# Attentions over keys: the next pair's transposes and projections moved behind the outputs and the first value products

## The chip, the cores and the metric

The kernel runs on one core of one Trainium2 chip. The metric is the device time of one execution in microseconds; lower is better. A kernel is compared with another by the median of several runs on the same chip.

## The reference, cut to what matters

A small transformer without training: 64 sequences of 64 tokens, width 128, float32. Four layers, each a cross-attention to a context (64 keys for every sequence) and a feed-forward part, both added to x:

```python
x = x + L0_xattn(layernorm(x), ctx);  x = x + L0_ffn(layernorm(x))
x = x + L1_xattn(layernorm(x), ctx);  x = x + L1_ffn(layernorm(x))
x = x + L2_xattn(layernorm(x), ctx);  x = x + L2_ffn(layernorm(x))
x = x + L3_xattn(layernorm(x), ctx);  x = x + L3_ffn(layernorm(x))
```

The change is in the code of three of the attentions, L1 to L3, with 16 heads of 8 columns each:

```python
q, k, v = x @ Wq + bq, ctx @ Wk + bk, ctx @ Wv + bv      # in 16 heads of 8
scores  = einsum('bhqd,bhkd->bhqk', q, k) / sqrt(8)
probs   = softmax(scores)        # L1, L3: over the keys; L2: over the queries
heads   = einsum('bhqk,bhkd->bhqd', probs, v)
out     = heads (L1)   or   heads @ Wo + bo (L2, L3)
```

L1 masks keys as well. L1 and L3 are the attentions over keys; L2 is the one over queries.

## The kernel before, in words

The 4096 tokens lie in 32 tiles of 128, two sequences to a tile. Each layer part is a stage with a barrier behind it: the wide attention of L0, its experts, then `narrow_attention` for L1 (`attn1`), an fp8 product, `narrow_attention` for L2 (`attn2`), experts, `narrow_attention` for L3 (`attn3`), experts. Here the stage of L1 is called the first attention, that of L2 the second and that of L3 the third.

`narrow_attention` (L655) works on duos, pairs of tiles, 16 in all. Each engine runs its own list of steps (`pipelined`, L113): in step s every engine handles duo p = s-1 (its projections), b = s-2 (scores, values, exponentials), c = s-3 (transposes of probabilities and value products) and, over keys, f = s-4 (normalised heads, output projection, residual). The first four steps and the last four are written out; the twelve between are a loop unrolled by four. So an attention over keys has steps 0 to 19; p exists in steps 1 to 16, c in 3 to 18 and f in 4 to 19. The order on an engine is the order in which its body lists the parts; engines meet through semaphores alone, and an engine that waits holds up all that stands behind.

TensorE, over keys, in a step (L1145): the scores of b (L1034; in the first attention also the mask, L1030); in the third attention the transposes of f's heads (`heads_back`, L1041); the transposes of the next x (`x_back`, L1051); the transposes of the first tile's probabilities (`probs_back`, L1063); in the third attention f's outputs (`outputs`, L1072); the projections of p (`project`: of the context, L1090, then of x, L1091); the first value products (`attend(c, 0)`, L1126); the second transposes (L1063); the values of b (`values`, L1108); the second value products (L1126). `keep_warm` (L642) is matmuls without a use: four in step 1 behind the projections, four in step 2 behind the values, and over queries three in each step behind the values.

ScalarE, over keys (L942): the copy of the transposed heads (L948, third attention only), of the transposed x into x_t (L951), the two copies of the first transposed probabilities (L963), the projections into col_t (L971) and row_t (L973), the next xhat (L981), the two copies of the second transposed probabilities (L963), the values into v_bd (L995), the two exponentials (L1002).

What these wait for: `project` for the copy of x_t; col_t for `project`; `values` for row_t, since both use bank 6; `attend(c, 0)` for the copies of the probabilities and, because the heads share a bank, for VectorE to have taken f's heads (first attention) or added f's outputs to x (third); the exponentials for VectorE's subtraction of the maxima.

VectorE, over keys (L891): it takes f's heads (L907, L909) and adds them (L915) or, in the third attention, the outputs (L854), takes the statistics (L928), the maxima of b's scores (L848) and subtracts them (L876). Ahead of step 16 it computes the norms of the first half of the tiles (`before_tail`, L931). GpSimd (POOL) spreads col_t over the banks' row groups (L772), which the next scores need, and prepares the residual (L759). SyncE (SP) loads the context four duos ahead.

Of the kernel before, what the change touches and what calls it, by code (L numbers as in the profile page):

```python
# [637 lines left out]
def keep_warm(core, bank, n):  # L638

    moving = core.w["minus_huge"][:, 0:8].rearrange("p t k -> p (t k)")  # L640
    for _ in range(n):
        core.nc.tensor.matmul(bank[:], core.w["route_lower"][:], moving, start=True, stop=True)  # L642


DUOS = TILES // 2
# [9 lines left out]
def narrow_attention(core, name, over_keys, masked_keys, later=(), early=True):  # L655

    nc, w, args = core.nc, core.w, core.args
    hd = D // HEADS
    scale = hd ** -0.5
    projects = name != "attn1"  # L660
# [5 lines left out]
    with ExitStack() as stack:  # L666
# [5 lines left out]
        x_t = sb("x_t", [P, 2 * P])  # L672
# [26 lines left out]
        xhat_ready, xt_made, xt_taken = sem("xhat_ready"), sem("xt_made"), sem("xt_taken")  # L699
# [9 lines left out]
        s_bank = core.bank[0:4]  # L709
        pt_bank = core.bank[4:6]  # L710
        p_bank = core.bank[6]
# [6 lines left out]
        with nc.Block() as block:  # L718
# [218 lines left out]
            @block.scalar  # L937
            def _(act):
                arrived(core, act, name)
                act.wait_ge(norm_ready, 1)  # L940

                def body(s):  # L942
                    f, a, c, b, p = stages(s)
                    if s.i is None and s.off == 3:
                        act.wait_ge(norm_ready, 2)
                    if f.inside(DUOS) and projects and over_keys:
                        act.wait_ge(ht_made, f.at(1, 1))
                        nc.scalar.copy(heads_t[:].rearrange(flat), h_bank[:, 0:256]).then_inc(ht_taken, 1)  # L948
                    if p.inside(DUOS):
                        act.wait_ge(xt_made, p.at(1, 1))  # L950
                        nc.scalar.copy(x_t[:], p_bank[:, 0:256]).then_inc(xt_taken, 1)  # L951
                    if a.inside(DUOS) and not over_keys:
                        act.wait_ge(headed, a.at(1, 1))
                        if a.past(1):
                            act.wait_ge(made_y, a.at(1, 0))
                        nc.scalar.copy(heads_t[:].rearrange("p t g q -> p (t g q)"), h_bank[:]).then_inc(ht_taken, 1)

                    def take_probs(t):
                        for n in range(2):
                            act.wait_ge(pt_made, c.at(4, 2 * t + n + 1))  # L960
                            if n == 0 and c.past(1):
                                act.wait_ge(headed, c.at(2, -1 + t))
                            nc.scalar.copy(probs_t[t][:, 4 * n:4 * n + 4].rearrange("p f q -> p (f q)"), pt_bank[n][:]  # L963
                                           ).then_inc(pt_taken, 1)
                    if c.inside(DUOS) and over_keys:
                        take_probs(0)
                    if p.inside(DUOS):
                        act.wait_ge(projected, p.at(1, 1))
                        if p.past(2):
                            act.wait_ge(scored, p.at(1, -1))  # L970
                        nc.scalar.activation(col_t[p.parity][:], p_bank[:, 256:512], ACT.Identity, bias=w[col_b][:, 0:1]  # L971
                                             ).then_inc(qk_taken, 1)
                        nc.scalar.activation(row_t[p.parity][:].rearrange(flat), p_bank[:, 0:256], ACT.Identity,  # L973
                                             bias=w[row_b][:, 0:1]).then_inc(qk_taken, 1)
                    if s.inside(DUOS):
                        if s.past(2):
                            act.wait_ge(xt_made, s.at(1, -1))
                        for t in range(2):
                            at = s.at(2, t)
                            one = slice(at, at + 1) if isinstance(at, int) else bass.ds(at, 1)  # L980
                            ins = nc.scalar.activation(xhat[s.parity][:, t], tile_of(core.x, s, 2, t), ACT.Identity,  # L981
                                                       bias=shift[:, one], scale=core.rstd[:, one])
                        ins.then_inc(xhat_ready, 1)
                    if c.inside(DUOS) and over_keys:
                        take_probs(1)
                    if b.inside(DUOS):
                        if over_keys:
                            act.wait_ge(v_made, b.at(1, 1))
                            if b.past(2):
                                act.wait_ge(headed, b.at(2, -2))  # L990
                            else:
                                act.wait_ge(zeroed, 6)
                            for h2 in range(2):
                                rows = slice(SEQ * h2, SEQ * h2 + SEQ)
                                ins = nc.scalar.copy(  # L995
                                    v_bd[b.parity][rows, :, :, :, h2, 0:hd].rearrange("p t b f d -> p (t b f) d"),
                                    p_bank[rows, 0:256].rearrange("p (n d) -> p n d", d=hd))
                            ins.then_inc(v_taken, 1)
                        act.wait_ge(shifted, b.at(1, 1))
                        for t in range(2):  # L1000
                            part = probs[b.parity][:, t].rearrange("p h k -> p (h k)")
                            nc.scalar.activation(part, part, ACT.Exp, scale=scale).then_inc(exped, 1)  # L1002
                pipelined(act, DUOS, LAG, body, 4)

            @block.tensor
            def _(pe):
# [31 lines left out]
                def heads_back(u):  # L1038
                    pe.wait_ge(normed, u.at(1, 1))
                    for t in range(2):  # L1040
                        ins = nc.tensor.transpose(h_bank[:, t * P:(t + 1) * P], heads[:, t], w["ident"][:])  # L1041
                    ins.then_inc(ht_made, 1)
# [11 lines left out]
                def probs_back(u, t):  # L1054
                    pe.wait_ge(exped, u.at(2, 1 + t))
                    for n in range(2):
                        if t == 1:
                            pe.wait_ge(pt_taken, u.at(4, 1 + n))
                        elif u.past(1):
                            pe.wait_ge(pt_taken, u.at(4, -1 + n))  # L1060
                        for g in range(4):
                            f = 4 * n + g
                            ins = nc.tensor.transpose(pt_bank[n][:, g * P:g * P + P],  # L1063
                                                      probs[u.parity][:, t, 2 * f:2 * f + 2].rearrange("p h k -> p (h k)"),
                                                      w["ident"][:])
                        ins.then_inc(pt_made, 1)
# [78 lines left out]
                def body(s):  # L1145
                    f, a, c, b, p = stages(s)
                    if b.inside(DUOS):
                        scores(b)
                    if f.inside(DUOS) and over_keys and projects:
                        heads_back(f)  # L1150
                    if p.inside(DUOS):
                        x_back(p)
                    if c.inside(DUOS) and over_keys:
                        probs_back(c, 0)
                    if f.inside(DUOS) and projects and over_keys:
                        outputs(f)
                    if a.inside(DUOS) and not over_keys:
                        attend_over_queries(a)
                    if p.inside(DUOS):
                        project(p)  # L1160
                    if a.inside(DUOS) and not over_keys:
                        outputs(a)
                    if s.i is None and s.off == 1:
                        keep_warm(core, s_bank[3], 4)
                    if c.inside(DUOS) and over_keys:
                        attend(c, 0)
                        probs_back(c, 1)
                    if b.inside(DUOS):
                        values(b)
                    if s.i is None and s.off == 2:  # L1170
                        keep_warm(core, core.bank[5], 4)
                    if b.inside(DUOS) and not over_keys:
                        keep_warm(core, core.bank[5], 3)
                    if c.inside(DUOS) and over_keys:
                        attend(c, 1)
                pipelined(pe, DUOS, LAG, body, 4)


# [1300 lines left out]
```

## Time and profile before

| | us |
|---|---|
| median of three runs | 1709.13 |
| lowest, highest | 1696.5, 1713.46 |
| the profiled execution | 1706.68 |
| its span, first to last instruction | 1704.9 |

Busy over the span: TensorE 79%, its weight loads 65%, VectorE 61%, ScalarE 54%, GpSimd 39%; the mean granted TensorE clock is 0.92. The first attention lies at about 662 to 798 us, the second at 852 to 1002, the third at 1288 to 1440. All rows are of this one execution; times in rows are in us from the span's start. In a profile PE is TensorE's matmuls and PEld its weight loads, DVE VectorE, ACT ScalarE, POOL GpSimd, SPq SyncE's queue. L951 is line 951 of the kernel. A busy PE is modelled at its ends, so that two matmul groups in a row seem to overlap a little. The clock is a share of the full 2.4 GHz: 1.00 is that level and 0.50 the other, 1.2 GHz.

### The profile page before, as it was taken

The numbers are of one execution on the slowest core, as the hardware profiler recorded it, in microseconds if no ns is written. First come the engines' busy times: TensorE is split into PE (matmuls) and PEld (weight loads), VectorE is DVE, ScalarE is ACT, GpSimd is POOL, SyncE is SP. The second block draws the span as 40 slices with busy tenths as digits, with TensorE's granted clock in tenths as the row PEclk, the third lists the DMA queues.
The fourth block names the chain that finished last, engine by engine and source line by source line (L and its number), as shares of the span: only waits on it lengthen the run. The fifth ranks groups of instructions, "written<-read, shape, count | busy, mean of one in ns | idle before, by whom it ended". The sixth has DMA issues, their size and how long they took to land. (4 is left out here: it accounts for less than half of the span.)

```text
span 1704.9 us, 44000 instructions
## 1 busy us (share of the span) xinstructions
PE 1348.2 (79%) x16892; PEld 1115.5 (65%) x16892; DVE 1048.1 (61%) x2491; ACT 914.4 (54%) x2034; POOL 660.2 (39%) x618
## 2 busy tenths in 40 slices
PE   4899999977999997995378774877746997588883
PEld 3687877865788886884146552877634885288883
DVE  5776767754444424897989978433347786843334
ACT  2565656542345444996545521555556884256564
POOL 2333333221000001331458724777742331367773
PEclk9999999997999999997589987999978997699997
DMA  8100000000000000430000010111130000011115
GB/s 295 50 18 18 18 18 18 2 2 1 1 1 1 1 1 18 123 108 1 1 26 18 10 51 4 47 50 48 48 130 23 17 12 26 25 45 53 52 52 173
DMA packets 49882, 68.42 MB, mean 40 GB/s; under 512 B 12464, under 2 KB 35632, under 8 KB 49200
## 3 DMA queue, kind: packets, MB, share of 16 engines
q1 hardware_dynamic: 40496, 47.16, 8.7%
q0 software_dynamic: 9216, 18.89, 3.7%
q8 instruction: 119, 1.95, 0.5%
q14 instruction: 51, 0.42, 0.1%
HBM read 50.29 MB, written 15.73 MB: 39 GB/s over the span
## 5 line engine op out<-in xcount | busy, mean ns | idle before, releaser
L1543 POOL DMA_INDIRECT moe_x_rows<-moe_rows,moe_source x144 | 151.4, 1051 | 51.6 <-issue 41.7
L1549 POOL DMA_INDIRECT moe_results<-moe_y_rows,moe_dest x144 | 144.8, 1005 | 44.9 <-issue 35.1
L772 POOL TENSOR_TENSOR attn_col_bd<-attn_col_t,group_mask_sb 128x1024 f32<-128x1024 f32 x48 | 91.1, 1898 | 181.1 <-ACT attn_row_t L973 181.1
L403 POOL TENSOR_TENSOR wide_probs<-wide_probs,wide_key_mask 128x512 f32<-128x512 f32 x64 | 83.2, 1320 | 195.6 <-ACT wide_probs L524 195.6
L1854 PE MATMUL bank<-moe_xb_t,moe_staged 128*128 128x128 f32 x1152 | 156.5, 280 | 0.0
L1854 PEld LDWEIGHTS bank<-moe_xb_t,moe_staged 128*128 128x128 f32 x1152 | 142.6, 195 | 0.3
L848 DVE TENSOR_REDUCE attn_top<-bank 128x8 f32<-128x512 f32 x192 | 120.1, 682 | 27.3 <-PE bank L1034 27.0
L1002 ACT ACTIVATE attn_probs<-attn_probs 128x1024 f32<-128x1024 f32 x96 | 96.3, 1050 | 55.9 <-DVE attn_probs L876 55.4
L1865 PE MATMUL bank<-moe_staged,moe_hidden 128*128 128x128 f32 x864 | 120.3, 275 | 0.3 <-ACT moe_hidden L1760 0.3
L742 POOL MEMSET attn_v_bd<- 128x576 f32 x4 | 2.3, 596 | 299.0 <-POOLq L166 299.0
L876 DVE TENSOR_TENSOR attn_probs<-bank,attn_top 128x512 f32<-128x512 f32 x192 | 118.0, 677 | 0.0
L1663 DVE TENSOR_TENSOR moe_hidden<-bank,moe_gate 128x256 f32<-128x256 f32 x104 | 44.2, 425 | 118.0 <-ACT moe_gate L1754 118.0
L1865 PEld LDWEIGHTS bank<-moe_staged,moe_hidden 128*128 128x128 f32 x864 | 108.3, 192 | 0.5 <-ACT moe_hidden L1760 0.5
L1760 ACT ACTIVATE moe_hidden<-bank,moe_staged 128x128 f32<-128x128 f32 x288 | 82.4, 369 | 44.9 <-PE bank L1854 44.8
L1839 PE MATMUL bank<-ident_sb,moe_x_rows 128*128 128x128 f32 x144 | 45.2, 314 | 71.5 <-DMA moe_x_rows<-moe_rows,moe_source 67.4
L2139 ACT ACTIVATE moe_router<-bank,moe_rb_sb 128x512 f32<-128x512 f32 x64 | 41.4, 689 | 94.1 <-PE bank L2243 70.0
L1839 PEld LDWEIGHTS bank<-ident_sb,moe_x_rows 128*128 128x128 f32 x144 | 20.5, 142 | 89.4 <-DMA moe_x_rows<-moe_rows,moe_source 81.4
L1034 PE MATMUL bank<-attn_col_bd,attn_row_t 32*64 32x256 f32 x1536 | 57.6, 389 | 25.6 <-DVE attn_probs L876 21.4
L963 ACT COPY attn_probs_t<-bank 128x512 f32<-128x512 f32 x128 | 69.2, 593 | 14.0 <-PE bank L1063 12.0
L1651 DVE COPY moe_staged<-moe_pack_sb 128x1156 f32 x72 | 56.1, 781 | 32.8 <-DVE moe_y_rows L1678 32.2
L1126 PEld LDWEIGHTS bank<-attn_v_bd,attn_probs_t 128*64 128x64 f32 x2048 | 66.8, 140 | 14.1 <-ACT attn_probs_t L963 9.0
L1678 DVE TENSOR_TENSOR moe_y_rows<-bank,moe_staged 128x128 f32<-128x128 f32 x72 | 21.0, 292 | 89.5 <-PE bank L1865 89.5
(306 smaller groups left out, 3784.2 us busy)
## 6 DMA issues: line engine op xcount, KB each, us to landing
moe_hot<-moe_results SPq DMA_DIRECT2D x32, 256.0 KB, 5.8
attn_ctx<-in_ctx_t SPq DMA_DIRECT2D x48, 128.0 KB, 2.2
moe_pack_sb<-in_moe_pack SPq DMA_DIRECT2D x8, 578.0 KB, 3.9
moe_w_sb<-in_moe_w SPq DMA_DIRECT2D x2, 2048.0 KB, 10.2
moe_rows<-moe_xhat SPq DMA_DIRECT2D x16, 256.0 KB, 2.0
moe_pack_sb<-in_moe_pack SPq DMA_DIRECT2D x9, 384.0 KB, 4.5
moe_x_rows<-moe_rows,moe_source POOLq DMA_INDIRECT x144, 2.6
moe_results<-moe_y_rows,moe_dest POOLq DMA_INDIRECT x144, 2.3
```

What stands on the lines that cost most here:

```text
L403: nc.gpsimd.tensor_tensor(probs[b.parity][:, :, h2], probs[b.parity][:, :, h2], keys, ALU.mult).then_inc(masked, 1)
L772: nc.gpsimd.tensor_tensor(col_bd[:], col_t[u.parity][:].unsqueeze(1).to_broadcast(shape), w["group_mask"][:].unsqueeze(2).to_broadcast(sha ...
L848: nc.vector.tensor_reduce(top[:, j], s_bank[j][:].rearrange("p (n k) -> p n k", k=SEQ), AX, ALU.max).then_inc(topped, 1)
L876: ins = nc.vector.tensor_tensor(probs[b.parity][:, :, 4 * j:4 * j + 4], s_bank[j][:].rearrange("p (t g k) -> p t g k", t=2, k=SEQ), top[:, ...
L963: nc.scalar.copy(probs_t[t][:, 4 * n:4 * n + 4].rearrange("p f q -> p (f q)"), pt_bank[n][:]).then_inc(pt_taken, 1)
L1002: nc.scalar.activation(part, part, ACT.Exp, scale=scale).then_inc(exped, 1)
L1126: ins = nc.tensor.matmul(h_bank[half(b), at:at + 2 * (hd + 1)], probs_t[t][:, f, half(b)], v_bd[u.parity][:, t, b, f].rearrange("p h d -> ...
L1543: nc.gpsimd.indirect_dma_start(x_rows[s % GATHERS][:], None, rows, bass.IndirectOffsetOnAxis(ap=source[:, s:s + 1], axis=0)).then_inc(gath ...
L1549: nc.gpsimd.indirect_dma_start(results, bass.IndirectOffsetOnAxis(ap=dest[:, b:b + 1], axis=0), y_rows[b % GATHERS][:], None).then_inc(sca ...
L1760: ins = nc.scalar.activation(hidden[m % 2][:, f], hid_bank[m % 2][:, f * P:(f + 1) * P], ACT.Gelu, bias=staged[b % STAGED][:, b1_at + f:b1 ...
L1854: ins = nc.tensor.matmul(bank[m % 2][:, at:at + P], weights[:, k * P:(k + 1) * P], rhs, start=True, stop=True)
L1865: ins = nc.tensor.matmul(y_bank[m % 2][:, 0:P], hidden[m % 2][:, f], weights[:, at:at + P], start=(f == 0), stop=(f == nf - 1))
```

## The change

Over keys, TensorE's list is now: scores, heads back, first transposes of the probabilities, outputs, x back, first value products, project, second transposes, values, second value products. ScalarE's copy of x_t moves behind the first two copies of the probabilities. In step 1 the four matmuls of `keep_warm` now come ahead of `project`. Over queries the order is as it was, but the four matmuls of `keep_warm` in step 2 are gone there. Nothing else differs; all waits are the same ones.

```diff
@@ ScalarE @@
+                def take_x(p):
+                    act.wait_ge(xt_made, p.at(1, 1))
+                    nc.scalar.copy(x_t[:], p_bank[:, 0:256]).then_inc(xt_taken, 1)
...
-                    if p.inside(DUOS):
-                        act.wait_ge(xt_made, p.at(1, 1))
-                        nc.scalar.copy(x_t[:], p_bank[:, 0:256]).then_inc(xt_taken, 1)
+                    if p.inside(DUOS) and not over_keys:
+                        take_x(p)
...
                     if c.inside(DUOS) and over_keys:
                         take_probs(0)
+                    if p.inside(DUOS) and over_keys:
+                        take_x(p)
@@ TensorE @@
                     if b.inside(DUOS):
                         scores(b)
-                    if f.inside(DUOS) and over_keys and projects:
-                        heads_back(f)
+                    if over_keys:
+                        if f.inside(DUOS) and projects:
+                            heads_back(f)
+                        if c.inside(DUOS):
+                            probs_back(c, 0)
+                        if f.inside(DUOS) and projects:
+                            outputs(f)
+                        if p.inside(DUOS):
+                            x_back(p)
+                        if s.i is None and s.off == 1:
+                            keep_warm(core, s_bank[3], 4)
+                        if c.inside(DUOS):
+                            attend(c, 0)
+                        if p.inside(DUOS):
+                            project(p)
+                        if c.inside(DUOS):
+                            probs_back(c, 1)
+                        if b.inside(DUOS):
+                            values(b)
+                        if s.i is None and s.off == 2:
+                            keep_warm(core, core.bank[5], 4)
+                        if c.inside(DUOS):
+                            attend(c, 1)
+                        return
                     if p.inside(DUOS):
                         x_back(p)
-                    if c.inside(DUOS) and over_keys:
-                        probs_back(c, 0)
-                    if f.inside(DUOS) and projects and over_keys:
-                        outputs(f)
...
-                    if c.inside(DUOS) and over_keys:
-                        attend(c, 0)
-                        probs_back(c, 1)
                     if b.inside(DUOS):
                         values(b)
-                    if s.i is None and s.off == 2:
-                        keep_warm(core, core.bank[5], 4)
-                    if b.inside(DUOS) and not over_keys:
                         keep_warm(core, core.bank[5], 3)
-                    if c.inside(DUOS) and over_keys:
-                        attend(c, 1)
```

## Rows read from the trace of the kernel before

**Rows 1.** The page, its first line.
```profile
span 1704.9 us, 44000 instructions
```
**Rows 2.** Windows of one step, first and third attention: busy us per engine, PEclk, DMA.
```profile
705.97:713.10 7.13, 7.13 (x152) 5.90 (x150) 6.52 (x13) 6.79 (x13) 2.82 (x4) 1.00 0.35 105
1344.70:1352.76 8.06, 7.63 (x140) 6.37 (x140) 6.52 (x14) 7.00 (x15) 2.58 (x2) 1.00 0.06 17
```
**Rows 3.** Waits, 684 to 763: who for whom, us in total, times, longest.
```profile
PEld bank L1126 <- ACT attn_probs_t L963: 3.6, 11, 0.3
ACT attn_col_t L971 <- PE bank L1091: 2.9, 11, 0.3
```
**Rows 4.** Waits, 1320 to 1400, third attention.
```profile
DVE x L854 <- PE bank L1072: 7.2, 10, 0.8
...
ACT attn_probs L1002 <- DVE attn_probs L876: 4.7, 10, 0.5
```
**Rows 5.** Timeline, ScalarE, first attention: start, us, instruction, count, [idle before].
```profile
705.97 2.01 ACT L1002 ACTIVATE attn_probs<-attn_probs 128x1024 f32<-128x1024 f32 x2
708.01 0.37 ACT L951 COPY attn_x_t<-bank 128x256 f32<-128x256 f32 x1
708.28 1.07 ACT L963 COPY attn_probs_t<-bank 128x512 f32<-128x512 f32 x2
709.60 0.47 ACT L971 ACTIVATE attn_col_t<-bank,attn_bk_sb 128x256 f32<-128x256 f32 x1 [0.24 <-PE bank L1091]
```
**Rows 6.** Timeline, TensorE, the same step.
```profile
707.30 0.44 PE L1051 MATMUL bank<-ident_sb,attn_xhat 128*128 128x128 f32 x2
...
708.45 0.68 PE L1090 MATMUL bank<-attn_ctx,attn_wk_sb 128*128 128x256 f32 x2
...
709.49 1.11 PE L1126 MATMUL bank<-attn_v_bd,attn_probs_t 128*64 128x18 f32 x32
710.54 1.09 PE L1063 MATMUL bank<-ident_sb,attn_probs 128*128 128x128 f32 x8
```
**Rows 7.** Timeline, a closing step of the first attention (no p).
```profile
782.07 1.09 PE L1063 MATMUL bank<-ident_sb,attn_probs 128*128 128x128 f32 x8
...
782.77 1.08 ACT L963 COPY attn_probs_t<-bank 128x512 f32<-128x512 f32 x2
783.50 1.11 PE L1126 MATMUL bank<-attn_v_bd,attn_probs_t 128*64 128x18 f32 x32 [0.33 <-ACT attn_probs_t L963]
```
**Rows 8.** Timeline, ScalarE, one step of the third attention.
```profile
1344.70 2.01 ACT L1002 ACTIVATE attn_probs<-attn_probs 128x1024 f32<-128x1024 f32 x2 [0.46 <-DVE attn_probs L876]
1346.73 0.37 ACT L948 COPY attn_heads_t<-bank 128x256 f32<-128x256 f32 x1
...
1348.85 0.47 ACT L971 ACTIVATE attn_col_t<-bank,attn_bk_sb 128x256 f32<-128x256 f32 x1 [0.49 <-PE bank L1091]
```
**Rows 9.** Timeline, TensorE, a closing step of the third attention.
```profile
1424.36 0.71 PE L1072 MATMUL bank<-attn_wo_sb,attn_heads_t 128*128 128x128 f32 x4
...
1425.63 1.11 PE L1126 MATMUL bank<-attn_v_bd,attn_probs_t 128*64 128x18 f32 x32 [0.56 <-DVE x L854]
```
**Rows 10.** Timeline, TensorE, step 1 of the first attention.
```profile
666.97 0.70 PE L1090 MATMUL bank<-attn_ctx,attn_wk_sb 128*128 128x256 f32 x2 [0.46 <-ACT attn_x_t L951]
...
667.94 1.03 PE L642 MATMUL bank<-minus_huge,route_lower_sb 128*128 128x512 bf16 x4
```
**Rows 11.** Timeline, ScalarE, end of step 16 of the first attention.
```profile
780.66 2.01 ACT L1002 ACTIVATE attn_probs<-attn_probs 128x1024 f32<-128x1024 f32 x2 [2.10 <-DVE attn_probs L876]
```
**Rows 12.** Timeline, TensorE, steps 2 to 4 of the second attention.
```profile
865.90 2.87 PE L642 MATMUL bank<-minus_huge,route_lower_sb 128*128 128x512 bf16 x7
...
868.70 1.12 PE L1034 MATMUL bank<-attn_col_bd,attn_row_t 32*64 32x256 f32 x32
...
876.46 2.01 PE L1034 MATMUL bank<-attn_col_bd,attn_row_t 32*64 32x256 f32 x32 [2.34 <-DVE attn_probs L876]
```
**Rows 13.** Windows, 2 us in the closing steps of the first attention.
```profile
780.00:782.00 2.00, 1.28 (x48) 0.90 (x48) 1.90 (x6) 1.34 (x2) 0.11 (x1) 1.00 0.00 0
```

## What the change was predicted to do

> **What bounds the kernel now.** I read the page first, for its span, 1704.9 us [rows 1]. The execution that it shows took 1706.68 us, 1.8 more; the median of the three runs shown, 1709.13, is 2.4 above that and lies inside their spread of 17 us. I count from 1706.7. Only the two attentions over keys are reordered. Each runs sixteen pairs of tiles through a four-deep pipeline, so next came the windows view of one step of each. In the first attention a step is 7.13 us, with ScalarE busy for 6.79 of it, TensorE 7.13 and VectorE 6.52; in the third it is 8.06 us [rows 2]. The reader should see that three engines are nearly full, so that a share of busy time can't say which one sets the step. A busy TensorE is modelled besides.
>
> The waits view decides. In eleven steps of the first attention ScalarE waits for one thing alone: the eviction to col_t waits for the project matmuls, 2.9 us or 0.26 a step. TensorE waits 0.33 a step ahead of its value products, for the copies of the transposed probabilities [rows 3]. In ten steps of the third, VectorE waits 7.2 us for the outputs and ScalarE's exponentials wait 4.7 us for VectorE [rows 4]. So in the first attention ScalarE sets the step, and every delay inside its list is a delay of the step. In the third VectorE sets it, with ScalarE only 0.47 behind.
>
> **The change part by part.** Let E be the start of the exponentials in a step of the first attention, 705.97. Now ScalarE goes from them to the copy of x_t at E+2.04, to the two copies of the probabilities at 2.31, and to col_t at 3.63 [rows 5]. TensorE projects at 708.45, E+2.48, so the project runs beside those copies, and col_t comes 1.15 after it starts [rows 5, 6]. This cover is what the change takes away: the project now stands behind the first value products, and those wait for the copies.
>
> The new order, step by step. The copies of the probabilities follow the exponentials at E+2.04, where the x_t copy was. Their transposes now come straight behind the scores, where the transposes of x began at 707.30, E+1.33. In the closing steps, where no next x exists and the order is already the new one, the copies begin 0.70 after the transposes, which gives 2.03: no new wait. There the value products begin 0.73 after the copies, so here at 2.77 [rows 7]. They hold TensorE for 1.05, from 709.49 to 710.54 [rows 6]: 3.82. The copy of x_t, 0.37 long and next on ScalarE after copies of 1.07, is over by 3.5 and is no longer late for anything [rows 5]. The project starts at 3.82 and col_t 1.15 later at most, at 4.97. I take 1.1 instead, because the project no longer begins after a wait on x_t: 4.92. So col_t is late by 4.92 - 3.63 = 1.29. Behind it on ScalarE wait row_t, the next xhat, the second pair of copies, the values' eviction and the next exponentials, a chain of 3.50 without a wait (705.97 + 7.13 - 709.60, [rows 2, 5]). For these wait POOL's spread, the second transposes and the next scores. POOL's spread keeps the room that it has, since row_t and the scores that need it move by the same amount; SP's loads are passed by nothing. The step becomes 8.42.
>
> Here the Trainium skill has a rule to weigh, in TensorE: Matmul & The Clock Gate, section HAM oscillation (it stands there with the queue depths). It says that TensorE's queue can fetch weights ahead of running matmuls while ScalarE's keeps strict order. By that rule the project's weights load beside the value products and the 1.15 shrinks; by the row's own 1.15, in every one of 26 steps, the sum would be 1.3 us higher. No run here separates the two.
>
> In the third attention E is 1344.70 and col_t starts at E+4.15 [rows 8]. The copy of the heads stays first on ScalarE and ends at 1347.10, E+2.40, and the outputs can't start before; moving the transposes of x behind them therefore gains next to nothing. Take them at 2.45. The first value products need the added x of VectorE. In a closing step, which has this order, they start 1.27 after the outputs [rows 9], so 3.72. They last 1.05, the project's answer takes 1.1, and col_t is at 5.87. From col_t to the exponentials ScalarE needs 3.91 less the wait of 0.46 on VectorE, 3.45 [rows 2, 8]. Step: 9.32 against 8.06, 1.26 more. VectorE, which set the old step, then has that much to spare.
>
> Counted over steps. Steps 3 to 16 hold both a c and a p. In step 16 VectorE has just run the norm of the first half of the tiles and ScalarE waits 2.10 for it [rows 11]; the delay hides there. Since VectorE is ahead by the added length of the step before, it starts that norm earlier by as much: I give back 1.3 in each attention, 2.6. First attention, steps 3 to 15: 13 x 1.29 = 16.8. Third attention, step 3 (no outputs yet, so as in the first) and steps 4 to 15: 1.29 + 12 x 1.26 = 16.4. Step 1 of both: the four warming matmuls now stand ahead of the project. They take 1.03 and the project waited 0.46 for x_t anyway, so 0.57 each, on the way to the first scores [rows 10]: 1.1.
>
> Second attention (over queries): its order is unchanged, but the four warming matmuls of step 2 are gone. The seven of now (four and three) run 2.87 us from 865.90, and the scores follow them at 868.70 [rows 12]. Without the four the scores could come 1.6 sooner. At the other end the clock could stay at its low level, where such scores took 2.01 in place of 1.12 [rows 12], and the project behind them would lose some 0.6 more: plus 1.5. I take -0.7, the gain less the slow scores. Sum: 16.8 + 16.4 + 1.1 - 2.6 - 0.7 = 31.0, and 1706.7 + 31.0 = 1737.7, say 1738 us.
>
> Bounds. A step can't gain more than ScalarE's 0.26 of waiting, and this only if the project came as early as now, which the written order excludes while the first value products wait for their copies. I take 0.9 to 1.5 a step: the low end is one value product's hold (1.05) less part of the old wait, the high end adds the slowest of the project's answers and a late outputs row. Over 26 steps that is 23 to 39; the other terms come to between -3 and 0 (the second attention from -1.6 to 1.5), so 20 to 38 or so.
>
> **The rivals.** *TensorE sets the step.* It is busy for 7.13 of 7.13 us in the first attention [rows 2], and the change takes x's transposes out of the way of the value products. Then TensorE's 0.33 wait ahead of these goes [rows 3], and 26 steps x 0.33 save 8.6: 1698 us, a little faster. It would decide if ScalarE reached col_t only after E+4.92, that is, with 1.3 us more to do ahead of it than it has. Against it: col_t already waits for the project [rows 3], so ScalarE is there first.
>
> *Only one attention pays.* In the third the step belongs to VectorE, which waits 0.72 a step for the outputs [rows 4]; if these came as much earlier as x's transposes take, ScalarE's delay might be met by VectorE's gain and the attention stays level. Then the sum is 16.8 + 0.6 - 1.3 - 0.7 = 15.4: 1722 us. Against it: the outputs hang on the copy of the heads behind the exponentials, not on x's transposes [rows 8].
>
> *The clock falls.* TensorE gets idle stretches of 0.7 us that it hadn't, ahead of the second value products. At the low level the scores take 2.01 for 1.12 [rows 12]; if everything grows like that, TensorE's 6.5 us of a step (7.13 less the waits) become about 12, 3.5 more than 8.42, and 26 steps cost 91 on top: about 1829 us. Against it: in 780 to 782, with TensorE busy for 1.28 of 2 us after an idle stretch, the granted clock was still 1.00, the level of 2.4 GHz [rows 13]. The Trainium skill speaks for this rival (TensorE: Matmul & The Clock Gate, section A second HAM failure mode: psum-queue depth-cycling): short idle moments between groups of matmuls can make the gate swing between its levels. The trace agrees only for the stretches where more is idle.
>
> **How the numbers follow.** The forecast gets 0.80, TensorE as the bound 0.06, one attention alone 0.07, the clock 0.07. The likeliest case's own bounds are 1727 to 1745; with the spread of the runs shown, about 8 us either way, the range is 1719 to 1752, which takes in the one-attention case. What a measurement of this kernel can tell from no change is about 1%, 17 us. The forecast and the clock case lie above it (0.87); the one-attention case at +0.9% and TensorE's at -0.5% fall within it, with a little to either side: slower 0.88, within 1% 0.09, faster 0.03.
>
> **What would show it.** Right: in the first attention ScalarE waits about 1.5 us a step ahead of col_t, for the project, in place of 0.26; steps are near 8.4 in the first and 9.3 in the third; exponentials in the third no longer wait for VectorE; the granted clock stays at 1.00 through both. The project starts behind 32 value products, with no wait for x_t. Wrong: steps of 7.1 or less in the first attention, or ScalarE's wait ahead of col_t unchanged (then TensorE was the bound); a third attention near 8.0 with VectorE's waits shorter; a clock below 1.00 in the steady steps.

## The result: 2.3% slower, and the profile after

The changed kernel takes 1747.8 us (median of 10 runs, 1739.2 to 1750.7) against 1708.5 for the kernel before in runs on the same chip: ratio 1.023, 95% interval 1.0202 to 1.0258. The forecast was 1738, with a range of 1719 to 1752. The profiled execution took 1742.7 us. Its span is 1740.9 against 1704.9 in [rows 1], so 36.0 us longer.

Line numbers move by five in the changed kernel: the project's second part is L1096 (L1091 before), the exponentials are L1007 (L1002), the value products L1131 (L1126), the transposes of the probabilities L1068 (L1063), the copy of x_t L944 (L951).

First the windows of one step of each attention, which answer to [rows 2] (columns as there):

```profile
725.70:733.89 8.19, 7.49 (x158) 6.14 (x165) 6.52 (x13) 6.58 (x14) 2.90 (x4) 1.00 0.22 63
1386.35:1395.79 9.44, 8.09 (x148) 6.57 (x150) 6.61 (x13) 6.95 (x14) 2.49 (x3) 1.00 0.05 16
```

The steps are 8.19 and 9.44 us long in place of 7.13 and 8.06. VectorE and ScalarE work about as much as before (6.5 to 7.0 us); nothing was added, the engines wait. The granted clock is 1.00 in both, so it is not the clock.

Then the waits of the first attention (692 to 775), answering to [rows 3], and of the third (1349 to 1433), answering to [rows 4]: who waited for whom, us in total, times, longest.

```profile
ACT attn_col_t L976 <- PE bank L1096: 15.4, 10, 1.6
DVE attn_inverse L907 <- PE bank L1131: 14.0, 10, 1.6
...
PE bank L1131 <- ACT attn_probs_t L966: 5.5, 10, 0.6
```

```profile
ACT attn_col_t L976 <- PE bank L1096: 21.7, 9, 2.5
...
DVE attn_inverse L907 <- PE bank L1131: 12.1, 8, 1.6
DVE x L854 <- PE bank L1077: 7.8, 9, 0.9
PE bank L1131 <- DVE x L854: 5.4, 9, 0.6
```

ScalarE's wait ahead of col_t grew from 0.26 to 1.54 us a step in the first attention and is 2.41 in the third. There the exponentials' wait for VectorE, 4.7 us in ten steps of [rows 4], is no longer in the list: VectorE has stopped setting that step. Its own wait moved to L907, for the second value products. VectorE's wait for the outputs, 0.87 a step against 0.72, did not shrink, though the transposes of x no longer stand ahead of them.

The timeline of a step of the first attention (both engines; start, us, instruction, count, idle before) answers to [rows 5] and [rows 6]:

```profile
725.70 2.00 ACT L1007 ACTIVATE attn_probs<-attn_probs 128x1024 f32<-128x1024 f32 x2
...
727.76 1.07 ACT L966 COPY attn_probs_t<-bank 128x512 f32<-128x512 f32 x2
...
728.39 1.13 PE L1131 MATMUL bank<-attn_v_bd,attn_probs_t 128*64 128x18 f32 x32
728.72 0.39 ACT L944 COPY attn_x_t<-bank 128x256 f32<-128x256 f32 x1
729.46 0.70 PE L1095 MATMUL bank<-attn_ctx,attn_wk_sb 128*128 128x256 f32 x2
...
730.63 0.47 ACT L976 ACTIVATE attn_col_t<-bank,attn_bk_sb 128x256 f32<-128x256 f32 x1 [1.52 <-PE bank L1096]
...
733.89 2.01 ACT L1007 ACTIVATE attn_probs<-attn_probs 128x1024 f32<-128x1024 f32 x2
```

With E at 725.70, the copies begin at E+2.06, the value products at 2.69, the project at 3.76 and col_t at 4.93; the forecast had 2.04, 2.77, 3.82 and 4.92. In every fourth step, where the loop turns, col_t is at 5.21 and the step is 8.46 us. From col_t to the next exponentials it is 3.26, not 3.50: the second transposes and the values are now ready when ScalarE comes to them. From xhat to the copies behind it takes 0.77 us and from these to the values' eviction 0.94, where it took 0.90 and 1.06.

And of the third attention, answering to [rows 8] and [rows 9]:

```profile
1376.89 2.01 ACT L1007 ACTIVATE attn_probs<-attn_probs 128x1024 f32<-128x1024 f32 x2
...
1379.35 0.71 PE L1077 MATMUL bank<-attn_wo_sb,attn_heads_t 128*128 128x128 f32 x4 [0.16 <-ACT attn_heads_t L952]
...
1380.21 0.42 DVE L854 TENSOR_TENSOR x<-bank,attn_based 128x256 f32 x1 [0.88 <-PE bank L1077]
...
1380.87 1.11 PE L1131 MATMUL bank<-attn_v_bd,attn_probs_t 128*64 128x18 f32 x32 [0.60 <-DVE x L854]
...
1381.92 0.70 PE L1095 MATMUL bank<-attn_ctx,attn_wk_sb 128*128 128x256 f32 x2
...
1383.09 0.47 ACT L976 ACTIVATE attn_col_t<-bank,attn_bk_sb 128x256 f32<-128x256 f32 x1 [2.40 <-PE bank L1096]
```

The outputs start at E+2.46 (2.45 forecast), released by the copy of the heads; the value products at 3.98 (3.72 forecast) and col_t at 6.20 (5.87).

Where the 36.0 us lie, from the first xhat of each attention to its last exponentials: first attention 142.3 against 124.5, plus 17.8; second 141.3 both times; third 158.7 against 137.1, plus 21.6. The rest of the program, which the change doesn't touch, is 3.4 shorter in this execution. The difference of the medians, 39.3, agrees with the sum over the attentions, 39.4, but that is in part luck: in the profiles of experiments 4 to 6 below, the first attention takes 141.3 in the new order and 124.5 in the old one, and the third 158.7 in the new and 139.1 and 138.9 in the old, which gives 16.8 and 19.7.

### The profile page after: what moved, and what is told of

It is laid out like the page before. It is cut to its first block and busy times, and to the rows that moved or that the text cites. A ratio compares the mean times of both kernels' runs of the same rounds, so it can differ in the third digit from the quotient of the medians.

```text
span 1740.9 us, 43992 instructions
## 1 busy us (share of the span) xinstructions
PE 1361.7 (78%) x16888; PEld 1116.2 (64%) x16888; DVE 1049.7 (60%) x2491; ACT 910.3 (52%) x2034; POOL 662.3 (38%) x618
## 5 line engine op out<-in xcount | busy, mean ns | idle before, releaser
L1007 ACT ACTIVATE attn_probs<-attn_probs 128x1024 f32<-128x1024 f32 x96 | 96.2, 1049 | 50.3 <-DVE attn_probs L876 49.5
L1131 PE MATMUL bank<-attn_v_bd,attn_probs_t 128*64 128x18 f32 x2048 | 72.5, 214 | 27.5 <-ACT attn_probs_t L966 16.0
L1131 PEld LDWEIGHTS bank<-attn_v_bd,attn_probs_t 128*64 128x64 f32 x2048 | 66.6, 138 | 38.9 <-ACT attn_probs_t L966 32.8
L1039 PE MATMUL bank<-attn_col_bd,attn_row_t 32*64 32x256 f32 x1536 | 60.3, 405 | 19.7 <-DVE attn_probs L876 14.2
```

The source lines that it names most:

```text
L1131: ins = nc.tensor.matmul(h_bank[half(b), at:at + 2 * (hd + 1)], probs_t[t][:, f, half(b)], v_bd[u.parity][:, t, b, f].rearrange("p h d -> ...
```

## The experiments

The step times below are means over steps 4 to 15 of a profiled execution, from the exponentials of one step to those of the next (for the kernel before 684.51 to 770.41 and 1312.54 to 1409.03, over 12). The kernel before has 7.16 and 8.04 in the first and third attention, the changed one 8.24 and 9.48.

**1. The project back ahead of the first value products**, x still copied late and transposed behind the outputs (against the changed kernel):

```diff
+                        if p.inside(DUOS):
+                            project(p)
                         if c.inside(DUOS):
                             attend(c, 0)
-                        if p.inside(DUOS):
-                            project(p)
```

Expected:

> The changed kernel, with the project alone put back ahead of the first value products; the transposes of x and the copy of x_t stay late. Theory (ScalarE's chain, the project's place and the copy's place both count): in the first attention the project waits for x_t, which is copied by E+3.4, so col_t starts at about E+4.6 instead of 5.0 and a step is about 7.9 us (before 7.13, changed 8.26); in the third about 8.3 to 8.4 (8.04, 9.47). Whole: 1748 - 13 x 0.36 - 12 x 1.1 = about 1730. Rival (TensorE's whole list sets the step, the place of a part in it doesn't matter): no change, about 1748. Rival (the project's place is all of it): about 1711.

Measured: 1732.9 us, ratio to before 1.0125 (1.0075 to 1.0174). Third attention 8.53, close to what was expected. First attention 8.20, far from the 7.9 expected and hardly below the changed kernel's 8.24. The timeline of a first-attention step (E at 719.86) tells why:

```profile
722.98 0.39 ACT L944 COPY attn_x_t<-bank 128x256 f32<-128x256 f32 x1
...
723.42 0.70 PE L1095 MATMUL bank<-attn_ctx,attn_wk_sb 128*128 128x256 f32 x2 [0.87 <-ACT attn_x_t L944]
...
724.67 0.47 ACT L976 ACTIVATE attn_col_t<-bank,attn_bk_sb 128x256 f32<-128x256 f32 x1 [1.30 <-PE bank L1096]
```

TensorE stands still for x_t, copied behind the probabilities, and projects at E+3.56, only 0.2 sooner than with the value products ahead. The answer takes 1.25 here, where TensorE starts from a halt, against 1.17. So col_t is at 4.81, against 4.93. In the third attention the value products also wait for VectorE's x, until E+3.98 (above), so that there the project's place is worth much more, some 0.9 us a step.

**2. The project alone moved behind the first value products**, x early (against the kernel before):

```diff
-                    if p.inside(DUOS):
+                    if p.inside(DUOS) and not (over_keys and c.inside(DUOS)):
                         project(p)
...
                     if c.inside(DUOS) and over_keys:
                         attend(c, 0)
+                        if p.inside(DUOS):
+                            project(p)
                         probs_back(c, 1)
```

> The kernel before, with the project alone moved behind the first value products; the transposes of x and the copy of x_t stay early, the order over queries and the warming matmuls stay. Theory: col_t can only come a value product's hold and a project's answer after the copies of the probabilities, so nearly the whole loss appears: step of the first attention about 8.4, third about 9.45, whole about 1708 + 13 x 1.3 + 12 x 1.4 + 1.3 = 1743. Rival (the late copy of x_t is what costs): about 1708, steps as before. Rival (only the first attention pays): about 1725.

Measured: 1746.2 us, ratio 1.0195 (1.0146 to 1.0244), steps 8.50 and 9.47. This one edit makes the whole loss: in the third attention exactly the changed kernel's step, in the first even 0.26 more, as the copies of the probabilities wait here behind that of x_t. Nine waits for the project ahead of col_t in the third attention (1349 to 1433) add up to:

```profile
ACT attn_col_t L971 <- PE bank L1091: 23.0, 9, 2.6
```

The two edits of the change thus stand so, as steps of the first and the third attention:

| | x_t copied early | x_t copied late |
|---|---|---|
| project ahead of the value products | 7.16 / 8.04 (before) | 8.20 / 8.53 (experiment 1) |
| project behind them | 8.50 / 9.47 (experiment 2) | 8.24 / 9.48 (changed) |

Late stands for the transposes of x behind the outputs too. Either one is enough for nearly all the loss in the first attention. In the third the project's place alone is; the late x alone costs 0.49 there. They don't add.

**3. ScalarE's next xhat moved into the wait that the change opened** (against the changed kernel; `next_xhat` holds the lines of L986 unchanged):

```diff
                     if p.inside(DUOS) and over_keys:
                         take_x(p)
+                    if over_keys:
+                        next_xhat(s)
                     if p.inside(DUOS):
                         act.wait_ge(projected, p.at(1, 1))
...
-                    if s.inside(DUOS):
+                    if not over_keys:
+                        next_xhat(s)
```

> The changed kernel, with ScalarE's next xhat moved ahead of col_t, into the wait that the change opened. Theory (ScalarE's chain sets the step in both attentions): the xhat leaves the chain behind col_t, 0.72 a step, so steps of about 7.5 and 8.75 and a whole of about 1748 - 26 x 0.72 = 1729; the wait ahead of col_t shrinks by as much. Rival (TensorE's list sets the step): no change, 1748.

Measured: 1738.7 us, ratio 1.0147 (1.0096 to 1.0197); against the changed kernel's 1747.8 (another set of runs) 9 us less (14 by the two ratios), where 19 were expected. The third attention did most of it: 8.80, 0.68 a step. The first gained 0.26, to 7.99. Against this, step 16 took 12.83 and 16.02 us in this profile, 5.1 more in all than in the changed kernel's. TensorE's full list isn't what stopped it; the waits (692 to 775) show a new last one:

```profile
ACT attn_col_t L989 <- PE bank L1102: 8.6, 11, 0.8
ACT attn_probs_t L977 <- PE bank L1074: 5.9, 10, 0.8
PE bank L1041 <- POOL attn_col_bd L772: 4.6, 10, 0.6
```

ScalarE's wait ahead of col_t halves, 1.54 to 0.78. With less work between row_t and the next exponentials, POOL's spread of col_t, which starts at row_t and takes 1.89, is no longer over in time: TensorE's next scores wait 0.46 for it, and ScalarE 0.59 for the transposes behind them. The chain is the same, from the project's answer on; it now runs over POOL.

**4 and 5. The new order in one attention alone** (the order over queries, with its warming matmuls, as before; the condition is `not projects` for the first attention and `projects` for the third):

```diff
-                    if p.inside(DUOS):
+                    if p.inside(DUOS) and not (over_keys and not projects):
...
                         take_probs(0)
+                    if p.inside(DUOS) and over_keys and not projects:
+                        act.wait_ge(xt_made, p.at(1, 1))
+                        nc.scalar.copy(x_t[:], p_bank[:, 0:256]).then_inc(xt_taken, 1)
...
+                    if over_keys and not projects:
...
+                        if c.inside(DUOS):
+                            probs_back(c, 0)
...
+                        return
                     if f.inside(DUOS) and over_keys and projects:
                         heads_back(f)
```

> The new order in the first attention alone; the second and third as before. Theory: the loss of the first attention alone, steps of 8.26 there and 8.04 in the third: about 1708 + 16 = 1724 to 1727. Rival (only the first attention pays, the third is level): about 1748.

> The new order in the third attention alone; the first and second as before. Theory: VectorE's waits give nothing back and ScalarE's chain takes the step over: steps of 9.47 in the third, 7.13 in the first, whole about 1708 + 20 = 1728. Rival (the third stays level, since its step belonged to VectorE): about 1708.

Measured: first alone 1725.2 us, ratio 1.0084 (1.0056 to 1.0112), steps 8.24 and 8.04. Third alone 1727.4 us, ratio 1.0113 (1.0081 to 1.0145), steps 7.16 and 9.48. Both attentions pay. 0.84% and 1.13% make 1.97%, which these intervals don't tell apart from the 2.3%. That the third stays level is ruled out.

**6. Over queries without the four warming matmuls of step 2** (against the kernel before):

```diff
-                    if s.i is None and s.off == 2:
+                    if s.i is None and s.off == 2 and over_keys:
                         keep_warm(core, core.bank[5], 4)
```

> The kernel before, without the four warming matmuls in step 2 of the second attention. Theory: the second scores come some 1.6 us sooner and the second attention is about 2 us shorter from its first to its last exponentials (127.9 before, 125.6 in the changed kernel); the whole about 1706, which its runs may not tell from no change. Rival (the clock stays low for longer and eats the gain): 127.9 or more.

Measured: 1709.3 us against 1710.6, ratio 0.9989 (0.9969 to 1.0009): no change that these runs can tell. In the profile the second attention, from its first xhat to its last exponentials, is 140.7 us against 141.3, 0.6 shorter: not the 2 us that was expected here, but the 0.7 of the forecast's sum. The other profiles bear it out in part. With the four matmuls (the kernel before, experiments 2, 4 and 5) it is 141.2 to 141.4. Without them it is 140.7 in four (experiments 1, 3, 6 and 8) and 141.3 in two (the changed kernel, experiment 7). The expectation's 125.6, from the first to the last exponentials in the changed kernel, can't be put down to the edit: experiments 2 and 4, which keep the matmuls, have 125.7 and 125.6.

**7. The warming matmuls of step 1 back behind the project** (against the changed kernel):

```diff
-                        if s.i is None and s.off == 1:
-                            keep_warm(core, s_bank[3], 4)
                         if c.inside(DUOS):
                             attend(c, 0)
                         if p.inside(DUOS):
                             project(p)
+                        if s.i is None and s.off == 1:
+                            keep_warm(core, s_bank[3], 4)
```

> The changed kernel, with the four warming matmuls of step 1 put back behind the project. Theory (the idle stretch ahead of the first scores, 2.9 to 3.0 us in the changed kernel and 2.0 to 2.1 before, is where the clock falls): granted clock 1.00 through steps 2 and 3 of both attentions, first scores 0.6 us sooner, third step of the first attention about 8.4 in place of 10.6; whole about 4 to 6 us less, 1742 to 1744. Rival (the fall of the clock there is chance): clock and steps as in the changed kernel, about 1747.

This was about the openings. In the changed kernel's profile the clock fell to its low level there, and step 3 of the first attention took 10.58 us. Measured: 1745.2 us, ratio 1.0203 (1.0168 to 1.0237), which is not told apart from the changed kernel. The step is 8.37 here with a full clock, but in the third attention's opening the clock still fell. The other runs decide against my theory. Experiment 4 has the same order in the first attention, with the matmuls ahead of the project, and its step 3 took 8.37 too. Experiment 6 has the old order in the third attention, and its clock fell there all the same. These windows are of the changed kernel's two openings, of the kernel before's third and of experiment 6's third (columns as in [rows 2], the clock third from the end):

```profile
657.00:674.00 17.00, 12.15 (x93) 6.31 (x94) 8.54 (x31) 5.80 (x15) 6.13 (x11) 0.71 0.12 33
...
1305.00:1321.00 16.00, 11.23 (x88) 5.65 (x94) 8.78 (x34) 7.37 (x16) 3.78 (x2) 0.71 0.04 10
```

```profile
1292.00:1306.00 14.00, 8.47 (x104) 4.53 (x103) 8.62 (x33) 7.48 (x16) 3.78 (x2) 1.00 0.04 12
```

```profile
1292.00:1308.00 16.00, 11.45 (x88) 5.55 (x94) 8.79 (x34) 7.28 (x16) 3.78 (x2) 0.71 0.04 10
```

So the clock in an opening differs from execution to execution in one and the same order, and no part of the result is put down to it beyond the one profile.

**8. An attempt to beat the kernel before**: xhat ahead of col_t in the first attention (as in experiment 3), all maxima ahead of the outputs in the third, and the edit of experiment 6:

```diff
-                        tops(b, (0, 1))
+                        tops(b, range(4))
                     if f.inside(DUOS) and projects:
                         take_outputs(f)
                     if b.inside(DUOS):
-                        tops(b, (2, 3))
                         shift_down(b)
```

> The kernel before, with three edits: in the first attention ScalarE's next xhat goes ahead of col_t, into the wait for the project; in the third VectorE takes all four maxima ahead of the outputs; the four warming matmuls of step 2 of the second attention are gone. Theory: steps of about 6.95 in the first, about 7.75 in the third, 2 us less in the second; whole about 1708 - 13 x 0.2 - 12 x 0.3 - 2 = 1700, faster than both. Rival (VectorE and TensorE are full in the first attention too): steps as before, about 1706.

Measured: 1710.0 us against 1710.6, ratio 1.0001 (0.9983 to 1.0019): no gain. The first attention's step stays at 7.14. The waits (692 to 760) say what took over:

```profile
ACT attn_probs_t L973 <- PE bank L1068: 3.9, 9, 0.5
```

ScalarE no longer waits ahead of col_t; it waits 0.43 a step for the second transposes instead, whose place in TensorE's list is the old one. The third attention's step fell to 7.87, 2 us in all. In the profile the first attention lost more than that behind its loop: steps 16 and 17 took 12.04 and 7.85 us, against 10.25 and 6.48.

## Why the prediction was right

**The place and the mechanism.** ScalarE's list sets the step, the project is taken from the cover of the copies and put behind the value products, and col_t and all behind it come late. Experiment 2 shows it with that single move. The first attention's step was forecast as 8.42 and measured 8.24, col_t at E+4.92 and 4.93; ScalarE's wait ahead of it "about 1.5" and 1.54. I counted the whole chain behind col_t as before, 3.50, as one without a wait; 0.24 of it was waiting, and that went.

**The place of x_t.** I called the copy of x_t "no longer late for anything". That holds for the order as a whole, since the project starts behind the value products anyway. Experiment 1 shows that by itself it costs as much in the first attention, so the sentence would have misled whoever put only the project back.

**The third attention.** Forecast 9.32, measured 9.48. The term that was too small is the start of the first value products. I took 1.27 behind the outputs from a closing step; here it is 1.52 (1379.35 to 1380.87), as VectorE's sum begins 0.86 behind the outputs, and not 0.74, and TensorE goes on 0.24 after it, not 0.11. So col_t came 0.33 later than forecast, and the step only 0.14, because here too the chain behind col_t was shorter, 3.26 for 3.45. That the two errors go against each other, here and over both attentions, is luck. The upper bound of 1.5 a step covered the loss: 1.44 was measured over steps 4 to 15.

**Step 16.** I gave back 1.3 us in each attention, because VectorE would start its norms earlier and the delay would hide in ScalarE's wait for it. VectorE did start earlier, 1.39 ahead of the exponentials of step 15 in the first attention, against 0.29. The step still took 10.21 us there (10.25 before) and 13.54 in the third (12.87 before). This step of the sum failed, by 3.2.

In the first attention the head start was lost on the way. The timeline of the changed kernel, VectorE and POOL at the start of the norms:

```profile
781.03 1.89 POOL L772 TENSOR_TENSOR attn_col_bd<-attn_col_t,group_mask_sb 128x1024 f32<-128x1024 f32 x1 [5.38 <-ACT attn_row_t L978]
...
781.91 1.06 DVE L201 TENSOR_TENSOR mean<-stats 128x16 f32<-128x16 f32 x1
782.88 0.78 POOL L759 TENSOR_TENSOR attn_based<-x,attn_constant 128x256 f32<-128x256 f32 x1
...
782.98 0.72 DVE L203 TENSOR_TENSOR norm_var<-stats 128x16 f32<-128x16 f32 x1
...
783.74 0.18 DVE L204 TENSOR_SCALAR mean<-mean 128x16 f32<-128x16 f32 x1
```

Two sums of 16 elements take 1.06 and 0.72 us, where their neighbours take 0.18. The first ends at 782.97, within 0.05 of the end of POOL's spread, the second at 783.70, with the end of POOL's next instruction at 783.66. VectorE came early into the time in which POOL works, and waited there. So the norms end 3.57 behind the start of those exponentials, against 3.61 before, and the next exponentials still wait for VectorE, 1.01 us. Before, the two sums beside which POOL works took less:

```profile
770.12 0.41 DVE L201 TENSOR_TENSOR mean<-stats 128x16 f32<-128x16 f32 x1
...
770.45 0.31 DVE L202 TENSOR_TENSOR norm_apart<-stats 128x16 f32<-128x16 f32 x1
```

The Trainium skill (SBUF — State Buffer, section SBUF: two separate sides) says that VectorE and GpSimd share a pair of ports which one of them holds for a whole instruction, and that an instruction of VectorE with two inputs in SBUF needs it, against one of GpSimd that reads SBUF. The trace agrees, with the ends just given. No experiment was made for this, but the ten profiles bear it out. In the norms ahead of step 16 of the first and third attention, 32 sums take more than 0.25 us, and each ends 0.04 to 0.05 behind the end of a POOL instruction that began before it. Where POOL runs nothing beside them (the third attention of the kernel before and of experiments 4 and 6), each takes 0.18 and the norms 3.53 us in all, against 5.11 in the third attention of the changed kernel.

In the third attention there was nothing for the delay to hide in. [rows 11] is of the first attention. In the third, ScalarE's exponentials of step 16 wait for VectorE in neither kernel, and its wait ahead of col_t, for the project, is longer now than before. These are col_t of that step before and after:

```profile
1418.39 0.48 ACT L971 ACTIVATE attn_col_t<-bank,attn_bk_sb 128x256 f32<-128x256 f32 x1 [1.60 <-PE bank L1091]
```

```profile
1454.20 0.47 ACT L976 ACTIVATE attn_col_t<-bank,attn_bk_sb 128x256 f32<-128x256 f32 x1 [2.49 <-PE bank L1096]
```

The profile of the changed kernel even flatters the first attention. TensorE stands idle for 1.92 us ahead of the first value products of step 16, for VectorE's heads, where it was 0.97 before. In the changed kernel's profile the granted clock stays at 1.00; in experiments 4 and 7, with the same order there, it is 0.50 for the next 6.8 us, and the step takes 11.95 and 11.94 in place of 10.21. The value products of the changed kernel and of experiment 4:

```profile
787.82 1.11 PE L1131 MATMUL bank<-attn_v_bd,attn_probs_t 128*64 128x18 f32 x32 [1.92 <-DVE attn_heads L909]
```

```profile
791.88 1.81 PE L1129 MATMUL bank<-attn_v_bd,attn_probs_t 128*64 128x18 f32 x32 [1.92 <-DVE attn_heads L909]
```

**The sum.** Forecast plus 31.0 for the profiled execution, measured plus 36.0. The 5.0 between them are: step 16, 3.2; step 3 of both attentions, at the low clock in this profile, 2.7 (10.58 and 8.93 less twice 7.13 and twice 1.29); the openings up to the first exponentials, 2.2 (1.4 and 1.9 longer where 1.1 was forecast for both); the second attention, 0.7, whose gain this profile doesn't show; steps 4 to 15, -0.4 (13.0 and 17.2 measured, 12 x 1.29 and 12 x 1.26 forecast: one too high and the other too low); and -3.4 in the rest of the program. These terms are of one pair of executions, and the ends of an attention differ between executions of one order: from the first xhat to the first exponentials the third attention takes 12.87 us in the kernel before, and 14.33 and 14.87 with the same order in experiments 4 and 6 (new order: 14.77 and, in experiment 5, 14.92); the first takes 16.11 in the changed kernel and 15.10 with the same order in experiment 4. Only the steps of the loop are alike in all.

**The project's answer.** I took 1.1 from the project's start to col_t, where the row had 1.15. It is 1.17 behind the value products (729.46 to 730.63) and 1.25 from a halt in experiment 1, so it did not shrink. The rule of the Trainium skill on weights loaded ahead, which the prediction weighs (TensorE: Matmul & The Clock Gate; it stands in section Architectural detail: the array is 16× 32×32, not 1× 128×128), may lie in the 0.08 between those two. Other things differ between them besides, and no run here shows it by itself.

**The rivals.** TensorE as the bound fell with the result itself; experiments 1 and 2 add that the place of a part in TensorE's list matters. One attention alone fell with experiments 4 and 5. The clock: 1.00 in the steady steps of both attentions, as the windows above show, with TensorE idle for 0.70 us of a step in the first and 1.35 in the third; the swing between levels that a rule of the Trainium skill made possible (TensorE: Matmul & The Clock Gate, section A second HAM failure mode: psum-queue depth-cycling) was not seen there. The clock did fall outside them, in step 16 of the first attention in experiments 4 and 7, behind 1.92 us in which TensorE was idle.

## What to carry to other kernels

Before moving a step within an engine's list, ask what runs beside it now and which list is full: the project was hidden beside two copies of ScalarE, and behind the product that needs those copies nothing was left to hide it. Where a shared, in-order list waits for the moved step, its delay reaches everything behind in that list, however early the other engine's own waits look better. And a wait that an edit fills is worth only the distance to the next one: 0.26 a step in the first attention in experiment 3, nothing in experiment 8.

## What was not expected of the hardware

VectorE's small sums ended with GpSimd's instructions, 1.06 us for one of 0.18. The granted clock in the opening of the third attention was 1.00 in one execution of the old order and 0.71 in another, and step 3 of the first attention took 8.37 or 10.58 us in executions of the new order; a single profile of these openings, or of step 16, says little. In an unrolled closing step TensorE went on 0.11 us after VectorE's sum, in the loop 0.24 after it.
